# A vision tower's front on one core: four engine orders rewritten, the first two weight casts moved from GpSimd to ScalarE, hidden units and down projections cut into parts

## The chip, the cores and the metric

The kernel runs on one core of one Trainium2 chip. The metric is device time in microseconds of one execution; three runs of the kernel before gave 499.64, 500.20 and 502.29, so the median is 500.2 us. TensorE (PE), VectorE (DVE), ScalarE (ACT), GpSimd (POOL) and the DMA queue of SyncE (SP) each work through a list of their own, in order, and meet at semaphores.

## What is computed

32 images of 96x96 are cut into 36 patches, embedded to 256 channels and normalised, and two special tokens are put ahead. Then come an attention-like layer with a recurrence over the tokens and a mixture of eight experts, in which every expert takes its 1024 best tokens:

```python
h = _L0_tok_ref(x, ...)                                  # patches @ W + b, plus positions, layer norm
h = concat([cls_tok, h], axis=1)
h = h + attn(_layernorm(h))
h = h + ffn(_layernorm(h))

# attn: q, k, v = x @ W + b (8 heads of 64)
attn = softmax(einsum('bhd,bhd->bh', q_t, k_t) * scale)  # over the heads
state = decay * state + (1 - decay) * attn * v_t         # scan over the tokens
out = layernorm((q * states + sigmoid(q * aug)) @ Wo + bo)

# ffn
scores = softmax(xt @ wg)
top_scores, sel = top_k(scores.T, 1024)
h = silu(routed @ w1) * (routed @ w3)
out = zeros.at[sel].add(h @ w2)
```

## The kernel before, in words

The 1152 patch tokens are nine tiles of 128 rows, held in three chunks (0, 1, 2) of three tiles; chunk 0 also has the two special tokens as a tile of their own, so its blocks are 386 columns wide and those of the others 384. Products are made in float16 with a high and a low part: three matmuls for each product (lines 1207, 1208 and 1209). ScalarE makes the high part, VectorE the low part.

The kernel has a **front** and an **expert part**. The front takes each chunk through token embedding, two norms, q, k and v, softmax, scan, output projection, residual sum, gate, and through the first expert's hidden units, which are computed for chunk 0 and 1 while the later chunks are still in the scan. The expert part runs the remaining 22 chunk-expert pairs in a fixed order, the middle four experts in a loop; it starts with `hidden` of expert 0 on chunk 2, beside which a search for the 1024th best score runs.

In the front the order of work is a list of stage names for each engine: `PE_ORDER`, `ACT_ORDER`, `DVE_ORDER`, `POOL_ORDER` (lines 352 to 364). A name has a letter, a chunk and a part, as in `R12`: block R of chunk 1, channel tile 2. Every engine goes through its list and waits at each stage for the semaphores that the stage needs, so an early entry whose data is late holds up everything behind it on its engine. The letters:

- `F` a piece of the pixels (embedding of chunk 2 on PE); `A`, `B`, `C` first norm, centring, second norm; `T` transpose for q, k, v; `Q`, `q`, `k`, `v` the projections and their reads; `S`, `L`, `A` on PE logits, softmax and transpose of the weights; `U`, `W`, `E` weights and constants.
- `V` on PE spreads the attention weights, `R` on DVE is a scan block (lines 1132, 1137, 1139, 1144), `P` splits its result into high (ACT, 774) and low (DVE, 1148), `O` on PE projects it.
- `O`, `N`, `Z` on DVE: statistics of the projection (818), centring (1158), the residual sum (1165) and its statistics (818). GpSimd turns each set of statistics into a factor and a shift (574 to 579). `N` on ACT (723) writes the normalised tokens.
- `G` transposes those, `M` computes the gate logits (1495), `G` on DVE and `K` on ACT are its softmax, `X` scales and transposes the tokens for expert 0.
- `H` is one of four hidden units of a chunk for expert 0: two products on PE, silu on ACT (679), gate times value on DVE (1009), high part on ACT (689), low part on DVE (1033). `D` is the down projection of the chunk.
- `I` on POOL casts all weights of expert 0 or 1 to float16 (588), `J` on DVE makes one of six pieces of the low part (810, `wl<-wst,wh`). `T` on POOL adds a bias to the token tile `H` (599).

After the lists PE waits for the last tokens of chunk 2 (`xs_lo`), transposes the scores, and ACT copies them out (792 to 794); this is the hand-over to the expert part, and everything later hangs on it in one order.

Of the kernel before, what the change touches and what calls it, by code (L numbers as in the profile page):

```python
# [108 lines left out]
def vit_tower(nc, xT, cls_tok, tok_w, added, selectors, vectors, small, wqkv, wo, w13, w2, k16_in, cand_in,  # L109
              out_patch, out_spec):  # L110
    with ExitStack() as ctx:
# [240 lines left out]
        PE_ORDER = """F20 F21 T00 T01 Q00 Q01 S00 Q02 S01 T10 Q03 S02 T11 S03 q10 k10 A0 v10 V00 q11 k11 V01 v11 S10 q12 k12 V02  # L352
                   v12 S11 T20 O00 q13 k13 V03 v13 O01 S12 T21 S13 O02 O03 A1 q20 k20 V10 v20 q21 k21 v21 S20 q22 k22 V11
                   v22 G00 S21 G01 q23 k23 V12 O10 M0 v23 S22 O11 S23 V13 X00 O12 X01 O13 H00 H01 A2 V20 H02 H03 V21 G10 D0
                   O20 G11 M1 V22 O21 V23 X10 O22 X11 H10 O23 H11 H12 H13 D1 G20 G21 M2 X20 X21""".split()
        ACT_ORDER = """F2 W1 U0 U1 U2 B0 T00 T01 U3 E0 q00 v00 q01 v01 q02 B1 v02 T10 q03 v03 T11 L0 q10 A0 v10 B2 q11 v11 P00
                    q12 P01 v12 T20 q13 P02 v13 T21 P03 L1 A1 q20 v20 q21 v21 q22 N0 P10 v22 G00 G01 q23 P11 v23 K0 X0 P12
                    X00 X01 P13 L2 H00 A2 H01 N1 H02 P20 H03 G10 G11 P21 K1 X1 P22 X10 X11 P23 H10 H11 H12 N2 H13 G20 G21
                    K2 X2 X20 X21""".split()
        DVE_ORDER = """F10 A0 F11 B0 F20 C0 F21 W0 W1 U1 T00 T01 U2 A1 Q00 B1 C1 Q01 A2 B2 Q02 T10 C2 E0 Q03 T11 U3 L0 Q10  # L360
                    R00 Q11 R01 P00 Q12 T20 R02 P01 Q13 R03 P02 T21 P03 L1 J00 O0 N0 Q20 J01 Z0 Q21 R10 J02 P10 Q22 J03 R11
                    P11 Q23 G0 R12 J04 P12 X00 X01 R13 J05 P13 L2 O1 H00 N1 H01 Z1 H02 R20 H03 P20 R21 P21 G1 R22 P22
                    X10 X11 R23 P23 H10 J10 H11 J11 J12 O2 N2 H12 J13 Z2 J14 H13 J15 G2 X20 X21""".split()
# [282 lines left out]
        def _(act):  # L646
# [25 lines left out]
            def hidden(e, par, c, m):  # L672
                static = isinstance(e, int)
                w, j = width(c), e * NCH + c
                n, i = j * HK + m, c * HK + m
# [10 lines left out]
                act.wait_ge(t_ready, n + 1)  # L686
                if not static or j >= 2:
                    act.wait_ge(dn_mm, j - 1)
                A.activation(Hh[:, (par + c) % 2, m, 0:w], Tt[:, m % 2, 0:w], ACT.Copy).then_inc(h_hi, 1)  # L689
# [114 lines left out]
        def _(dve):  # L804
# [196 lines left out]
            def hidden(e, par, c, m):  # L1001
                static = isinstance(e, int)
                w, j = width(c), e * NCH + c
                n, i = j * HK + m, c * HK + m
# [27 lines left out]
                dve.wait_ge(h_hi, n + 1)  # L1032
                V.tensor_tensor(Hl[:, (par + c) % 2, m, 0:w], Tt[:, m % 2, 0:w],  # L1033
# [597 lines left out]
```

## Time and profile before

| | us |
|---|---|
| median of three runs | 500.2 |
| the profiled execution | 500.72 |
| its span, first to last instruction | 498.9 |
| PE busy | 420.6 |
| DVE busy | 318.2 |
| ACT busy | 187.8 |
| POOL busy | 104.4 |
| PE busy from 290 to 480 us | 190.0 of 190 |
| PE busy from 80 to 208 us | 82.3 of 128 |
| mean granted TensorE clock | 0.929 |

The profiled execution took 500.72 us, of which 1.8 us lie outside the span; it stands 0.5 us above the median. Shares over the whole span mix two quite different parts: a front in which every engine has gaps, and an expert part in which PE has none for 190 us. A gap has the form [idle time <- what ended it]. The granted clock is one at 2.4 GHz and one half at 1.2 GHz; a mean between them says how long each held.

### The profile page before, as it was taken

The numbers are of one execution on the slowest core, as the hardware profiler recorded it, in microseconds if no ns is written. First come the engines' busy times: TensorE is split into PE (matmuls) and PEld (weight loads), VectorE is DVE, ScalarE is ACT, GpSimd is POOL, SyncE is SP. The second block draws the span as 40 slices with busy tenths as digits, with TensorE's granted clock in tenths as the row PEclk, the third lists the DMA queues.
The fourth block names the chain that finished last, engine by engine and source line by source line (L and its number), as shares of the span: only waits on it lengthen the run. The fifth ranks groups of instructions, "written<-read, shape, count | busy, mean of one in ns | idle before, by whom it ended". The sixth has DMA issues, their size and how long they took to land.

```text
span 498.9 us, 8098 instructions
## 1 busy us (share of the span) xinstructions
PE 420.6 (84%) x3026; PEld 284.6 (57%) x3026; DVE 318.2 (64%) x668; ACT 187.8 (38%) x372; POOL 104.4 (21%) x102
## 2 busy tenths in 40 slices
PE   7969979793658645567988899999999999999995
PEld 5846546462326324334655576676676676676774
DVE  4868789846654571289769758368468467564353
ACT  5557544532233312533224243343343443443321
POOL 1154323200100010050305705116205205200000
PEclk9999899785867876699999999999999999999998
DMA  8800600000000000050014400401203100000001
GB/s 293 332 1 1 252 1 2 0 1 0 0 1 0 2 0 0 4 175 1 2 54 172 175 1 14 163 1 62 112 0 121 52 0 0 1 1 2 1 33 69
DMA packets 7742, 26.24 MB, mean 53 GB/s; under 512 B 2030, under 2 KB 2510, under 8 KB 6558
## 3 DMA queue, kind: packets, MB, share of 16 engines
q1 hardware_dynamic: 7678, 25.82, 13.9%
q8 instruction: 20, 0.33, 0.3%
q14 instruction: 12, 0.10, 0.1%
q0 software_dynamic: 32, 0.00, 0.0%
HBM read 24.50 MB, written 1.32 MB: 52 GB/s over the span
## 4 chain that ended last, share of the span: by engine, by line
PE 58%; DVE 27%; ACT 6%; issue 5%; POOL 2%; DMA 1%; DVEq 0%; SPq 0%; ACTq 0%
PE bank L1207 18%; PE bank L1208 18%; PE bank L1209 18%; DVE front L1009 2%; DVE stats L818 2%; DVE front_weights L1033 2%; DVE front L1137 2%; DVE front L810 2%; DVE wl L810 1%; ACT Y L723 1%; DVE front L1139 1%; POOL rstd L575 1%; ACT front_weights L689 1%; PE bank L1495 1%; DVE front L1132 1%
## 5 line engine op out<-in xcount | busy, mean ns | idle before, releaser
L1009 DVE SCALAR_TENSOR_TENSOR front<-bank,front 128x384 f32<-128x384 f32 (+1 forms) x96 | 53.3, 555 | 92.5 <-PE bank L1209 81.3
L689 ACT ACTIVATE front_weights<-front 128x384 f16<-128x384 f32 (+1 forms) x96 | 50.3, 524 | 113.9 <-DVE front L1009 113.9
L1207 PE MATMUL bank<-front,wh 128*128 128x386 f16 (+1 forms) x256 | 84.7, 331 | 9.9 <-ACT front L679 6.2
L1207 PE MATMUL bank<-wh,front_weights 128*128 128x256 f16 x288 | 80.2, 278 | 13.6 <-DVE front_weights L1033 12.3
L1208 PE MATMUL bank<-front,wh 128*128 128x386 f16 (+1 forms) x256 | 84.7, 331 | 0.0
L1209 PE MATMUL bank<-front,wl 128*128 128x386 f16 (+1 forms) x256 | 84.3, 329 | 0.0
L1208 PE MATMUL bank<-wl,front_weights 128*128 128x256 f16 x288 | 80.0, 278 | 0.0
L1209 PE MATMUL bank<-wh,front_weights 128*128 128x256 f16 x288 | 80.0, 278 | 0.0
L1033 DVE TENSOR_TENSOR front_weights<-front,front_weights 128x384 f16<-128x384 f32 (+1 forms) x96 | 64.3, 669 | 23.5 <-ACT front_weights L689 22.8
L679 ACT ACTIVATE front<-bank 128x384 f32<-128x384 f32 (+1 forms) x96 | 46.0, 479 | 74.8 <-PE bank L1209 74.5
L610 POOL TENSOR_TENSOR odd_chunk<-y2T,front 128x384 f32<-128x384 f32 (+1 forms) x42 | 49.1, 1202 | 109.2 <-DMA front<-raw_rows_sp 40.4
L1207 PE MATMUL bank<-odd_chunk,wh 128*128 128x384 f16 x128 | 43.5, 340 | 4.6 <-DVE front L1009 3.4
L1207 PE MATMUL bank<-front_weights,front 128*128 128x256 f16 x94 | 28.1, 298 | 18.4 <-DVE front L1148 15.1
L1208 PE MATMUL bank<-odd_chunk,wh 128*128 128x384 f16 x128 | 43.5, 340 | 0.0
L1209 PE MATMUL bank<-odd_chunk,wl 128*128 128x384 f16 x128 | 43.4, 339 | 0.0
L1207 PEld LDWEIGHTS bank<-front,wh 128*128 128x128 f16 x256 | 24.9, 97 | 29.1 <-ACT front L679 7.0
L1207 PEld LDWEIGHTS bank<-wh,front_weights 128*128 128x128 f16 x288 | 28.7, 100 | 19.7 <-DVE front_weights L1033 13.5
L810 DVE SCALAR_TENSOR_TENSOR wl<-wst,wh 128x512 f16<-128x512 f32 x48 | 37.6, 785 | 0.0
L588 POOL TENSOR_SCALAR wh<-wst 128x3072 f16<-128x3072 f32 x8 | 22.3, 2792 | 63.0 <-PE bank L1209 63.0
L1209 PEld LDWEIGHTS bank<-front,wl 128*128 128x128 f16 x256 | 25.2, 98 | 17.6 <-issue 1.2
L574 POOL TENSOR_SCALAR var_eps<-mean 128x3 f32<-128x3 f32 (+1 forms) x12 | 5.7, 473 | 139.5 <-DVE mean L821 139.5
L1208 PEld LDWEIGHTS bank<-front,wh 128*128 128x128 f16 x256 | 25.1, 98 | 15.6 <-issue 0.9
(205 smaller groups left out, 702.6 us busy)
## 6 DMA issues: line engine op xcount, KB each, us to landing
wst<-w SPq DMA_DIRECT2D x8, 1024.0 KB, 4.8
wst<-w SPq DMA_DIRECT2D x8, 512.0 KB, 6.4
front<-score_rows SPq DMA_DIRECT2D x6, 576.0 KB, 6.3
front<-xT SPq DMA_DIRECT2D x4, 576.0 KB, 8.5
wst<-wqkv SPq DMA_DIRECT2D x1, 1536.0 KB, 14.1
front<-xT SPq DMA_DIRECT2D x3, 384.0 KB, 5.2
out_patch<-front SPq DMA_DIRECT2D x3, 384.0 KB, 2.4
wst<-tok_w SPq DMA_DIRECT2D x3, 256.0 KB, 4.5
```

The costliest lines, as they stand in the source:

```text
L588: G.tensor_scalar(wh[:, par], wst[:, par], SW, 0.0, ALU.mult, ALU.add).then_inc(ew_hi, 1)
L610: ins = G.tensor_tensor(X32[:, k, a:a + w], y2T[:, k, a:a + w], sB[:, par, a:a + w], ALU.mult)
L679: A.activation(sg[:, m % 2, 0:w], hidden_bank(static, e, i, 0)[:, 0:w], ACT.Silu, scale=1.0 / (SXS * SW)).then_inc(silu_ready, 1)
L689: A.activation(Hh[:, (par + c) % 2, m, 0:w], Tt[:, m % 2, 0:w], ACT.Copy).then_inc(h_hi, 1)
L810: return V.scalar_tensor_tensor(out=out, in0=src, scalar=scale, in1=hi, op0=ALU.mult, op1=ALU.subtract)
L818: steps.did(V.bn_stats(stats[:, i, :], src(i)))
L1009: V.scalar_tensor_tensor(out=Tt[:, m % 2, 0:w], in0=hidden_bank(static, e, i, 1)[:, 0:w], scalar=ST_ / (SXS * SW), in1=sg[:, m % 2, 0:w], ...
L1033: V.tensor_tensor(Hl[:, (par + c) % 2, m, 0:w], Tt[:, m % 2, 0:w], Hh[:, (par + c) % 2, m, 0:w], ALU.subtract).then_inc(h_lo, 1)
L1137: steps.then(V.tensor_tensor_scan(STt[:, a:a + B * SEG], DEC[:, a:a + B * SEG], U[:, a:a + B * SEG], 0.0, ALU.mult, ALU.add))
L1207: mm(out, ah, bh, start=start and i == 0, stop=False, skip_group_check=free)
L1208: mm(out, ah, bl, start=False, stop=False, skip_group_check=free)
L1209: ins = mm(out, al, bh, start=False, stop=stop and i == len(pairs) - 1, skip_group_check=free)
```

## The change

All four lists are written anew. Beside that four things change in the code:

- `POOL_ORDER` loses `I0` and `I1`; ScalarE makes the high parts of the weights of experts 0 and 1 instead, each in two halves (`I00`, `I01`, `I10`, `I11`). GpSimd keeps the casts for experts 2 to 7.
- `hidden` on ACT and DVE is cut in two, so that in the front the first half (`H`: silu, gate times value) and the second half (`h`: high and low part) are entries of their own, with other work between.
- On PE the down projection `D` and the second embedding piece of chunk 2, `F21`, are cut into single tiles (`D00` to `D12`, `F210` to `F212`).
- Two waits count anew, since there are two casts for each of the first two experts.

No product, norm or scan block is added or left out.

```diff
-        POOL_ORDER = "A0 C0 T0 A1 C1 A2 T1 C2 T2 I0 O0 I1 Z0 O1 Z1 O2 Z2".split()
+        POOL_ORDER = "A0 C0 A1 T0 C1 A2 T1 C2 T2 O0 Z0 O1 Z1 O2 Z2".split()
...
-                elif stage[0] == "I":
-                    weights_hi(c, c)
...
-            def hidden(e, par, c, m):
+            def gate_silu(e, par, c, m):
...
+            def hidden_hi(e, par, c, m):
+                static = isinstance(e, int)
+                w, j = width(c), e * NCH + c
+                n = j * HK + m
+                act.wait_ge(t_ready, n + 1)
+                if not static or j >= 2:
+                    act.wait_ge(dn_mm, j - 1)
+                A.activation(Hh[:, (par + c) % 2, m, 0:w], Tt[:, m % 2, 0:w], ACT.Copy).then_inc(h_hi, 1)
...
+                    gate_silu(0, 0, c, m)
+                elif stage[0] == "h":
+                    hidden_hi(0, 0, c, m)
+                elif stage[0] == "I":
+                    act.wait_ge(ew_in[c], 32)
+                    half = slice(m * EK * HID * 3 // 2, (m + 1) * EK * HID * 3 // 2)
+                    A.activation(wh[:, c, half], wst[:, c, half], ACT.Copy, scale=SW).then_inc(ew_hi, 1)
...
+            def hidden_lo(e, par, c, m):
+                w, n = width(c), (e * NCH + c) * HK + m
+                dve.wait_ge(h_hi, n + 1)
+                V.tensor_tensor(Hl[:, (par + c) % 2, m, 0:w], Tt[:, m % 2, 0:w],
+                                Hh[:, (par + c) % 2, m, 0:w], ALU.subtract).then_inc(h_lo, 1)
...
-                            dve.wait_ge(ew_hi, e + 2)
+                            dve.wait_ge(ew_hi, e + 4)
...
-                    dve.wait_ge(ew_hi, c + 1)
+                    dve.wait_ge(ew_hi, 2 * c + 1 + m // 3)
...
-            def down(e, par, c):
+            def down(e, par, c, tiles=range(TPC)):
...
-                for i in range(TPC):
+                for i in tiles:
...
-                    tok_piece(c, m)
+                    tok_piece(c, m, sl if len(stage) == 3 else sl[int(stage[3]):][:1])
```

What the lists do to an engine is seen in its program.

On GpSimd, from the bias add for chunk 2 to the first norms of the output projection (`mean20` to `mean30` are chunk 0's statistics), before:

```order
L599 TENSOR_TENSOR H<-H,vec 128x768
L588 TENSOR_SCALAR wh<-wst 128x3072
L574 TENSOR_SCALAR var_eps<-mean20 128x4
L575 TENSOR_TENSOR rstd20<-var_eps,minus_half 128x4
L588 TENSOR_SCALAR wh<-wst 128x3072
L574 TENSOR_SCALAR var_eps<-mean30 128x4
```

and after:

```order
L601 TENSOR_TENSOR H<-H,vec 128x768
L576 TENSOR_SCALAR var_eps<-mean20 128x4
L577 TENSOR_TENSOR rstd20<-var_eps,minus_half 128x4
L576 TENSOR_SCALAR var_eps<-mean30 128x4
L577 TENSOR_TENSOR rstd30<-var_eps,minus_half 128x4
```

The two casts of 3072 columns are gone from between the norms.

On ScalarE, from the silu of expert 0's first hidden unit on chunk 0 (`front<-bank2`) on; `Y<-H,shift31,rstd31` is `N1`, the normalised tokens of chunk 1, and `front<-front,half32` are the high parts `P` of chunk 2's scan blocks. Before:

```order
L679 ACTIVATE front<-bank2 128x386
L689 ACTIVATE front_weights<-front 128x386
L768 ACTIVATE attn_T<-bank3 16x384
L679 ACTIVATE front<-bank2 128x386
L689 ACTIVATE front_weights<-front 128x386
L723 ACTIVATE Y<-H,shift31,rstd31 128x256 x3
L679 ACTIVATE front<-bank2 128x386
L689 ACTIVATE front_weights<-front 128x386
L774 ACTIVATE front<-front,half32 128x384
L679 ACTIVATE front<-bank2 128x386
L689 ACTIVATE front_weights<-front 128x386
L777 ACTIVATE y2T<-bank7 128x384 x2
```

and after:

```order
L688 ACTIVATE front_weights<-front 128x386
L784 ACTIVATE front<-odd_chunk,half32 128x384
L678 ACTIVATE front<-bank2 128x386
L778 ACTIVATE attn_T<-bank3 16x384
L688 ACTIVATE front_weights<-front 128x386
L678 ACTIVATE front<-bank2 128x386
L688 ACTIVATE front_weights<-front 128x386
L678 ACTIVATE front<-bank2 128x386
L688 ACTIVATE front_weights<-front 128x386
L784 ACTIVATE front<-front,half32 128x384 x3
L733 ACTIVATE Y<-H,shift31,rstd31 128x256 x3
L784 ACTIVATE front<-front,half32 128x384
```

`N1` stood between the second and the third hidden unit; now all four units and three of chunk 2's `P` stand ahead of it, and the transposed gate inputs (`y2T`) stand behind the last `P`.

On VectorE, in the hidden units of chunk 1 (`L1009`, `L1033`, after: `L1024`, `L1031`); `mean22`, `mean32` are the statistics of chunk 2. Before:

```order
L1009 SCALAR_TENSOR_TENSOR front<-bank6,front 128x384
L1033 TENSOR_TENSOR front_weights<-front,front_weights 128x384
L810 SCALAR_TENSOR_TENSOR wl<-wst,wh 128x512 x2
L818 BN_STATS stats<-bank4 128x6 x2
L818 BN_STATS stats<-bank5 128x6
L821 BN_AGGR mean22<-stats 128x2 x3
L1158 SCALAR_TENSOR_TENSOR Y<-bank4,mean22,vec 128x256 x2
L1158 SCALAR_TENSOR_TENSOR Y<-bank5,mean22,vec 128x256
L1009 SCALAR_TENSOR_TENSOR front<-bank6,front 128x384
L1033 TENSOR_TENSOR front_weights<-front,front_weights 128x384
L810 SCALAR_TENSOR_TENSOR wl<-wst,wh 128x512
L1165 SCALAR_TENSOR_TENSOR H<-Y,rstd22,H 128x256 x3
```

and after:

```order
L1189 SCALAR_TENSOR_TENSOR H<-Y,rstd22,H 128x256 x3
L834 BN_STATS stats<-H 128x6 x3
L837 BN_AGGR mean32<-stats 128x2 x3
L826 SCALAR_TENSOR_TENSOR odd_chunk<-bank7,odd_chunk 128x384 x2
L1024 SCALAR_TENSOR_TENSOR front<-bank6,front 128x384
L1031 TENSOR_TENSOR front_weights<-front,front_weights 128x384
L1024 SCALAR_TENSOR_TENSOR front<-bank6,front 128x384
L1031 TENSOR_TENSOR front_weights<-front,front_weights 128x384
L1024 SCALAR_TENSOR_TENSOR front<-bank6,front 128x384
L1031 TENSOR_TENSOR front_weights<-front,front_weights 128x384
L1024 SCALAR_TENSOR_TENSOR front<-bank6,front 128x384
L1031 TENSOR_TENSOR front_weights<-front,front_weights 128x384
```

Chunk 2's norm and residual sum stood among the four units of chunk 1; now they end ahead of them, and the low parts of expert 1's weights (`wl`) stand behind them.

## Rows read from the trace of the kernel before

**Rows 1.** Busy time by stretch: PE, PEld, DVE, ACT, POOL (instructions), granted clock, DMA share, GB/s.

```profile
core 0: us, PE busy (x) PEld busy (x) DVE busy (x) ACT busy (x) POOL busy (x), PEclk, DMA share, GB/s
...
80.00:125.00 45.00, 32.86 (x185) 20.82 (x183) 32.40 (x74) 17.67 (x32) 6.91 (x7) 0.76 0.00 1
125.00:166.00 41.00, 27.45 (x163) 16.85 (x161) 21.55 (x49) 12.19 (x25) 2.64 (x6) 0.80 0.00 0
166.00:208.00 42.00, 21.95 (x117) 13.36 (x117) 18.63 (x45) 12.08 (x22) 3.13 (x6) 0.73 0.00 1
...
290.00:480.00 190.00, 190.00 (x1439) 133.05 (x1438) 111.08 (x189) 71.29 (x158) 41.09 (x28) 1.00 0.10 35
```

**Rows 2.** Waits of DVE from 80 to 210 us: total us, times, longest.

```profile
DVE mx L826 <- PE bank L1495: 12.3, 3, 9.0
DVE front L1009 <- ACT front L679: 10.5, 5, 4.0
DVE front L1148 <- ACT front L774: 9.3, 5, 5.4
DVE odd_chunk L810 <- ACT odd_chunk L787: 5.7, 3, 2.4
DVE front_weights L1033 <- ACT front_weights L689: 4.7, 8, 0.6
DVE front L1009 <- PE bank L1209: 3.8, 2, 2.3
DVE front L810 <- ACT front L787: 3.3, 1, 3.3
DVE sm L831 <- ACT ex L780: 2.7, 3, 2.2
```

**Rows 3.** Timeline of DVE, 57 to 86 us: start, us, operation [idle before <- releaser].

```profile
57.43 0.17 DVE L1122 TENSOR_TENSOR sp_state<-bank,front 128x8 f32<-128x8 f32 x1 [1.09 <-PE bank L1448]
...
60.84 1.93 DVE L1144 SCALAR_TENSOR_TENSOR front<-front 128x386 f32<-128x386 f32 x1
...
63.86 2.39 DVE L1137 TENSOR_TENSOR_SCAN front<-front 128x416 f32<-128x416 f32 x1
...
70.12 0.56 DVE L810 SCALAR_TENSOR_TENSOR front<-bank,front 128x384 f16<-128x384 f32 x1 [1.41 <-ACT front L736]
...
79.10 0.18 DVE L826 TENSOR_REDUCE mx<-bank 128x3 f32<-128x24 f32 x1
...
85.30 2.58 DVE L810 SCALAR_TENSOR_TENSOR wl<-wst,wh 128x512 f16<-128x512 f32 x1
```

**Rows 4.** Timeline of POOL, 60 to 88 us.

```profile
60.12 2.23 POOL L599 TENSOR_TENSOR H<-H,vec 128x768 f32<-128x768 f32 x1 [7.16 <-ACT Y L723]
62.32 3.06 POOL L588 TENSOR_SCALAR wh<-wst 128x3072 f16<-128x3072 f32 x1
...
84.60 2.75 POOL L588 TENSOR_SCALAR wh<-wst 128x3072 f16<-128x3072 f32 x1
```

**Rows 5.** Timeline of ACT, 7 to 17 us: two pixel casts of 768 and 1152 columns.

```profile
7.32 0.84 ACT L656 ACTIVATE front<-front 128x768 f16<-128x768 f32 x1 [0.52 <-DMA front<-xT]
...
15.87 1.16 ACT L656 ACTIVATE front<-front 128x1152 f16<-128x1152 f32 x1 [1.61 <-DMA front<-xT]
```

**Rows 6.** Timeline of DVE, 107 to 214 us.

```profile
107.20 0.19 DVE L826 TENSOR_REDUCE mx<-bank 128x4 f32<-128x32 f32 x1 [2.75 <-PE bank L1495]
...
190.47 0.56 DVE L1009 SCALAR_TENSOR_TENSOR front<-bank,front 128x384 f32<-128x384 f32 x1 [3.71 <-ACT front L679]
...
192.09 0.69 DVE L810 SCALAR_TENSOR_TENSOR wl<-wst,wh 128x512 f16<-128x512 f32 x1
201.74 0.18 DVE L826 TENSOR_REDUCE mx<-bank 128x3 f32<-128x24 f32 x1 [8.96 <-PE bank L1495]
...
207.71 0.56 DVE L810 SCALAR_TENSOR_TENSOR odd_chunk<-bank,odd_chunk 128x384 f16<-128x384 f32 x1 [1.69 <-ACT odd_chunk L787]
...
213.03 0.56 DVE L1009 SCALAR_TENSOR_TENSOR front<-bank,front 128x384 f32<-128x384 f32 x1 [3.87 <-PE bank L1209]
```

More of the change, by code:

```diff
@@ L338, in then @@
                 self.wait()
[L352 to L363, printed above, removed]
@@ L364, in vit_tower @@
-        POOL_ORDER = "A0 C0 T0 A1 C1 A2 T1 C2 T2 I0 O0 I1 Z0 O1 Z1 O2 Z2".split()
+        PE_ORDER = """F20 T00 T01 F210 Q00 F211 Q01 F212 S00 Q02 S01 T10 Q03 S02 T11 S03 q10 A0 k10 V00 v10 q11 k11 V01 v11
+                   S10 q12 k12 O00 V02 v12 S11 T20 q13 k13 O01 V03 v13 S12 T21 O02 S13 O03 A1 q20 k20 V10 v20 q21 k21 v21
+                   S20 q22 k22 V11 v22 S21 q23 G00 k23 G01 V12 M0 v23 O10 S22 O11 S23 V13 X00 O12 X01 H00 H01 O13 A2 H02
+                   V20 H03 V21 D00 O20 V22 D01 O21 V23 D02 O22 G10 O23 G11 M1 X10 X11 H10 H11 H12 H13 G20 D10 G21 D11 M2
+                   D12 X20 X21""".split()
@@ new lines, in vit_tower @@
+        ACT_ORDER = """F2 W1 U0 U1 U2 B0 T00 T01 q00 v00 U3 q01 v01 E0 B1 q02 v02 T10 q03 v03 T11 L0 q10 A0 v10 B2 q11 P00
+                    v11 q12 P01 v12 T20 q13 I00 P02 v13 T21 I01 P03 L1 A1 q20 v20 q21 v21 q22 N0 P10 G00 G01 q23 v22 P11 K0
+                    v23 X0 P12 X00 L2 X01 H00 h00 P13 H01 A2 h01 H02 h02 H03 h03 P20 P21 P22 N1 P23 G10 G11 K1 X1 X10 X11
+                    H10 h10 H11 h11 N2 H12 h12 H13 h13 G20 G21 I10 K2 X2 X20 X21 I11""".split()
+        DVE_ORDER = """F10 A0 F11 B0 F20 C0 A1 W1 F21 W0 T00 T01 U1 U2 Q00 B1 C1 Q01 A2 E0 B2 Q02 C2 T10 Q03 T11 U3 L0 Q10
+                    R00 Q11 P00 R01 Q12 P01 R02 T20 Q13 P02 R03 T21 P03 L1 O0 N0 Q20 Z0 Q21 R10 Q22 P10 R11 J00 Q23 P11 G0
+                    R12 J01 P12 X00 L2 X01 J02 J03 R13 H00 P13 h00 H01 J04 h01 O1 H02 N1 h02 R20 H03 J05 h03 R21 P20 R22
+                    P21 Z1 R23 P22 P23 O2 N2 G1 Z2 X10 X11 H10 h10 H11 h11 H12 h12 H13 h13 G2 J10 X20 J11 X21 J12 J13 J14
+                    J15""".split()
@@ L680, in hidden @@
                              scale=1.0 / (SXS * SW)).then_inc(silu_ready, 1)
+            def hidden_hi(e, par, c, m):
[6 more added lines that the diff above has]
+                A.activation(Hh[:, (par + c) % 2, m, 0:w], Tt[:, m % 2, 0:w], ACT.Copy).then_inc(h_hi, 1)
+            def hidden(e, par, c, m):
+                static = isinstance(e, int)
+                n, i = (e * NCH + c) * HK + m, c * HK + m
+                gate_silu(e, par, c, m)
                 for ahead, piece in token_pieces(static, e, i):
@@ L685, in hidden @@
                     tokens_hi(1 - par if ahead else par, piece)
[L686 to L689, printed above, removed]
+                hidden_hi(e, par, c, m)
                 if static and n == 19:
@@ L1011, in hidden @@
                                        op1=ALU.mult).then_inc(t_ready, 1)
+            def hidden_lo(e, par, c, m):
[3 more added lines that the diff above has]
+                                Hh[:, (par + c) % 2, m, 0:w], ALU.subtract).then_inc(h_lo, 1)
+            def hidden(e, par, c, m):
+                static = isinstance(e, int)
+                n, i = (e * NCH + c) * HK + m, c * HK + m
+                gated(e, par, c, m)
                 if static:
@@ L1031, in hidden @@
                         weights_lo(1 - par, i - 6)
[L1032 to L1034 removed]
+                hidden_lo(e, par, c, m)
                 if static:
@@ L1180, in _ @@
                 elif stage[0] == "H":
-                    hidden(0, 0, c, int(stage[2]))
+                    gated(0, 0, c, m)
+                elif stage[0] == "h":
+                    hidden_lo(0, 0, c, m)
             def unit(e, par, c):
@@ L1301, in down @@
                                        free=True)
+                if TPC - 1 not in tiles:
+                    return
                 if c == 0:
@@ L1362, in _, with tok_piece @@
                 mm(bank[7][:, 0:P], zero16[:], zero16[:], start=True, stop=True)
-            def tok_piece(c, i):
+            def tok_piece(c, i, slots=None):
                 if c == 0:
@@ L1368, in tok_piece @@
                 pe.wait_ge(px_lo, px_pieces_until(c - 1) + i + 1)
-                for s in slots_of(c):
+                slots = slots_of(c) if slots is None else slots
+                for s in slots:
                     if s:
@@ L1378, in tok_piece @@
                     pe.wait_ge(added_lo, 1)
-                    for s in slots_of(c):
+                    for s in slots:
                         mm(tok_out(s), selector[0:RALL, s * P:(s + 1) * P], add_hl[:], start=False, stop=True,
@@ L1500, in _ @@
                 elif stage[0] == "D":
-                    down(0, 0, c)
+                    down(0, 0, c, (m,))
                 elif stage[0] == "X":
```

10 lines of the change are left out of this document (3 added, 7 removed).

## The prediction, made before the result was known

> **What bounds the kernel now.** I read the busy time by stretch first. From 290 to 480 us PE is busy for 190.0 of 190 us at full clock [rows 1]: no change of the front's order can shorten that part, only start it earlier. In the three stretches from 80 to 208 us PE is busy for 32.86, 27.45 and 21.95 us of 128, at a granted clock of 0.73 to 0.80, and DVE for 32.40, 21.55 and 18.63 us, 72.6 us in all [rows 1]. No engine is full there: the front is bound by waits that go round between DVE, ACT and PE. So I read next what DVE waits for: the eight largest groups from 80 to 210 us come to 52.3 us [rows 2]. DVE takes part in nearly every link of the chain (scan, low parts, norms, softmax, gate), so this list serves as the account: 129.2 us pass from chunk 1's softmax at 79.10 us to the end of the last token split at 207.71 + 0.56 = 208.27 us [rows 3, 6], and they are DVE's work plus those waits. After 208.27 the expert part follows in an order that the change doesn't touch; a gain at that hand-over is a gain of the whole, unless something else sets the pace behind it.
>
> **The change part by part.** I put each group of waits against the place that it has in the new lists.
>
> *Gate logits, 12.3 us in 3* [rows 2]. Two of these count: 2.75 us at 107.20 and 8.96 us at 201.74 [rows 6]. The first goes: PE now has M0 ahead of v23 and O10, and DVE comes to it later. The second is the chain from chunk 1's last low part through the down projection and two transposes to M2. Now one of the projection's three tiles stands behind M2, and one transpose ahead of the projection. It can't be under 3 (two tiles, a transpose and the logits are left) nor above 8.96; I take 6 for the group.
>
> *Gate times value, 10.5 us behind ACT's silu and 3.8 us behind PE* [rows 2]. The longest were 4.0 us and, at 190.47, 3.71 us [rows 2, 6]: ACT stood at N1 or N2, which waited for a residual sum that DVE had only just written, and the silu was queued behind it. N1 now stands behind all four units of chunk 0. N2 still stands between the second and the third unit of chunk 1, but DVE ends chunk 2's Z before these units, so N2 costs only its own run. Chunk 1's units in return follow each other with nothing between, and their first one starts on an idle PE. 14.3 become about 6.5 (bounds 3 and 11).
>
> *High part of the scan's result, 9.3 us in 5, longest 5.4* [rows 2]. The 5.4 us were P21 on ACT behind a gate transpose that PE had queued behind a whole down projection; in the new ACT list P20, P21 and P22 stand ahead of N1 and the gate inputs. 3.9 stay. New are P13, which ACT reaches only after h00, and P23 behind N1, about 1 each: 6 (4 to 9).
>
> *Tokens for expert 0, 5.7 in 3 and 3.3 in 1* [rows 2]. The 3.3 us are X01; chunk 1's softmax L2 now fills it. The others are round trips of a single PSUM bank between PE, ACT and DVE and stay: 5.
>
> *Low part behind the high part, 4.7 in 8, and the softmax's exponentials, 2.7 in 3* [rows 2]. Cutting H from h puts other work into chunk 0's four; chunk 1's four keep 0.6 each: 3. The exponential of K0 stood behind a read of v23 that PE hadn't made; now K0 comes ahead of it: 0.9.
>
> *New waits.* R22 needs V22, which PE has behind O20, which needs P20's low part that DVE has just made; and O2 stands right behind P23, whose projection it reads. The trace of before has no such place; the nearest rows are hand-overs of 0.6 and 3.9 us [rows 2]; 1.35 each, 2.7.
>
> That is 6 + 6.5 + 6 + 5 + 3 + 0.9 + 2.7 = 30.1 us of waits for 52.3: **22.2 us less**.
>
> *Casts taken from GpSimd.* The cast at 62.32 runs to 65.38, and a scan that was next at 63.86 took 2.39 us and ended only after it; the cast at 84.60 runs to 87.35, and the low-part piece issued at 85.30 took 2.58 us and ended 0.53 us after it [rows 3, 4]. So the two held DVE up by about 65.38 - 63.86 = 1.5 and 87.35 - 85.30 = 2.05 us. **2.05** belong to this stretch, 1.5 to the next paragraph but one. What they cost on ACT: 768 columns take 0.84 us and 1152 take 1.16 [rows 5], so 1536 take about 1.48 (an estimate along these two rows). Of four, I10 lies beside PE's work for M2: nothing, and up to 1.5 if M2 is early. I11 stands ahead of the copy of the scores at the hand-over: **0.5 lost** (0 to 1.5).
>
> *Low weight parts J12 to J15* move behind the last token split: 4 x 0.69 = **2.76** [rows 6]. What hides them is DVE's wait of 3.87 us for the first products of the expert part [rows 6]; without that cover they come back in full.
>
> *Before 79.10 us.* The scan's cast goes (1.5). The wait of 1.41 us for T20 goes, since R02 now fills it, and so does most of the 1.09 us of R00 behind V00, which PE has ahead of v10 [rows 3]; against that, k10 is behind the softmax's transpose. I00 and I01 stand on ACT ahead of P02 and P03: 2 x 1.48, of which I count 2 on the path. The pieces of chunk 2's embedding move behind the first chunk's transposes, which frees DVE's and GpSimd's early norms by some 2.5 us but puts PE's same work later; the two end level. 1.5 + 1.4 + 0.6 - 2 = 1.5; I take **1.0** (-1 to 2.5).
>
> One collision stays. T2's bias add at 60.12 runs to 62.35, and DVE's step at 60.84 took 1.93 us and ended only after it [rows 3, 4]: about 1.5 us lost. Now it falls on a P or R step, and by that row costs 1.5 as before. The Trainium skill (SBUF — State Buffer, section "SBUF: two separate sides") has the pair of ports that VectorE and GpSimd share as an exclusive lock, taken by whichever operation is first, the other fully blocked. The rows agree with that; by it the price would be anything up to the add's whole 2.23 us, and the gain up to 0.7 us smaller.
>
> Sum: 22.2 + 2.05 + 2.76 + 1.0 - 0.5 = **27.5 us**. From the profiled execution's own 500.72 us that leaves 473.2. That execution stands 0.5 us above the median of 500.2, so I say **473.0**.
>
> **The rivals.**
>
> *A third of the waits come back.* Each link goes DVE, ACT, PE, and a list made for certain durations slips where PE runs at half clock: in the new order PE has some 63 us of full-clock work (32.86 x 0.76 + 27.45 x 0.80 + 21.95 x 0.73 [rows 1]) in about 101 us. With 15 us of its own waits it needs a mean clock of 63 / 86 = 0.73, which is just what it had. For it: no slack. Against: DVE, not PE, stands at the end of most waits that go. If 8 to 15 of the 27.5 us come back: 481 to 488.
>
> *Slower: the clock.* If PE, cut into smaller pieces with waits between, stays at 1.2 GHz through the stretch, 63 us of work become 126; with 15 us of waits that is 141 for 129.2, which takes the whole gain and 12 us more: **512**. It decides from a mean clock of 63 / (129.2 - 15) = 0.55 down. Against it: the rows stand at 0.73 to 0.80 with longer gaps than the new order has. The Trainium skill (TensorE: Matmul & The Clock Gate, section "HAM oscillation — how this bites in real kernels") says that a kernel whose short bursts are parted by waits starts every burst at the low clock; the means between the two levels show that some bursts here do.
>
> *It does only what its words say.* If the order is as good as the old one and only the two casts count, 1.5 + 2.05 us less what ACT takes up: 498. The chain's waits behind N1, N2 and P21 speak against it.
>
> *Better.* All waits at their low bounds: about 7 us more, 466.
>
> **How the numbers follow.** Forecast (467 to 480): 0.66. A third comes back (481 to 488): 0.19. Casts alone: 0.04. Slower by the clock: 0.05. Better: 0.06. The range goes from the better case to the middle of the first rival: **465 to 484**. About 0.5% (2.5 us) is what a measurement of this kernel can tell from no change. Faster 0.93, same 0.02 (the edge of the casts-alone case), slower 0.05.
>
> **What would show it.** Right: the last token split of chunk 2 ends near 181 us; the waits of DVE up to there come to about 30 us; PE is still full and at full clock in the loop; the expert part from the hand-over on takes as long as before (290.4 us). The first unit of chunk 0 should come about 15 us earlier, the first of chunk 1 about 13. Wrong: a granted clock below 0.65 between 80 and 180 us; ACT standing for several us at N2, I10 or I11 with silus behind it; a wait of DVE for PE's V22 of 4 us or more; or a hand-over that is early while the search beside the expert part waits as long as is gained.

## The result and the profile after

The changed kernel takes **472.43 us** (median of four runs, 470.69 to 473.08), the kernel before, in the same comparison, 499.92: a ratio of **0.944**, 95% interval 0.939 to 0.949. The forecast was 473.0 in a range of 465 to 484. The profiled execution took 473.08 us with a span of 471.3; before it was 500.72 and 498.9.

Lines have moved. In the changed kernel the three matmuls of a product are L1233 to L1235, gate logits L1524, silu L678, gate times value L1024, the parts of a hidden unit L688 (ACT) and L1031 (DVE), those of the scan's result L784 and L1172, a scan block L1156 to L1168, token copies L797 and L826, norm statistics L834, ACT's weight cast L805.

Busy time by stretch, columns as in [rows 1], with the hand-over at about 180 us and the loop from 262:

```profile
80.00:125.00 45.00, 39.94 (x239) 24.45 (x239) 36.95 (x94) 21.60 (x41) 5.30 (x8) 0.89 0.00 1
125.00:166.00 41.00, 25.35 (x153) 16.58 (x153) 26.41 (x60) 14.05 (x26) 4.80 (x10) 0.75 0.00 1
166.00:180.00 14.00, 9.62 (x72) 7.24 (x72) 4.89 (x12) 7.57 (x14) 0.00 (x0) 1.00 0.00 0
...
262.00:452.00 190.00, 190.00 (x1439) 133.12 (x1438) 111.07 (x189) 71.51 (x157) 41.06 (x28) 1.00 0.10 35
```

The loop is as it was, 190.00 of 190 us and the same 1439 matmuls. In front of the hand-over DVE's work fills 68.3 of 100 us where it filled 72.6 of 128, and PE's 74.9 us stand where 82.3 stood: the same work, 64 and 63 us if each stretch is weighted with its clock, at a higher mean clock (64 / 74.9 = 0.86 for 63 / 82.3 = 0.77).

What DVE waits for from 75 to 182 us, columns as in [rows 2]:

```profile
DVE front L1024 <- PE bank L1235: 5.8, 5, 3.8
DVE front L1172 <- ACT front L784: 4.8, 5, 1.5
DVE mx L842 <- PE bank L1524: 4.5, 1, 4.5
DVE odd_chunk L826 <- ACT odd_chunk L797: 4.1, 3, 1.7
DVE front_weights L1031 <- ACT front_weights L688: 3.4, 5, 1.0
DVE front L1156 <- PE bank L1477: 2.1, 1, 2.1
DVE stats L834 <- PE bank L1235: 2.0, 1, 2.0
DVE front L1024 <- ACT front L678: 1.3, 1, 1.3
DVE sm L847 <- ACT ex L790: 1.1, 3, 0.5
DVE front L826 <- ACT front L797: 0.7, 1, 0.7
```

Less the 0.80 us of L1172 that lie ahead of L1, this is 29.0 us, two new waits (L1156, L834) among them, where the list of before came to 52.3 [rows 2]. The silu's 10.5 us are 1.3, the longest wait for a high part is 1.5 instead of 5.4, and of the gate's three waits M2's alone is left, with 4.46 for 8.96.

The timeline of DVE at the marks of the prediction: the softmaxes of chunk 0 (53.66) and 1 (80.07), P00, the first hidden unit of chunk 0 (114.54) and 1 (161.21), the two new waits (134.24, 147.75), M2, X21 and the first unit of the expert part:

```profile
53.66 0.18 DVE L842 TENSOR_REDUCE mx<-bank 128x4 f32<-128x32 f32 x1
...
58.23 0.62 DVE L1124 SCALAR_TENSOR_TENSOR odd_chunk<-bank,bk_s,odd_chunk 128x384 f32<-128x384 f32 x1 [2.80 <-PE bank L1235]
...
64.78 1.20 DVE L1172 SCALAR_TENSOR_TENSOR front<-front 128x386 f16<-128x386 f32 x1
...
80.07 0.18 DVE L842 TENSOR_REDUCE mx<-bank 128x3 f32<-128x24 f32 x1
...
114.54 0.56 DVE L1024 SCALAR_TENSOR_TENSOR front<-bank,front 128x386 f32<-128x386 f32 x1 [1.09 <-PE bank L1235]
...
134.24 0.56 DVE L1156 TENSOR_TENSOR front<-bank,front 128x384 f32<-128x384 f32 x1 [2.09 <-PE bank L1477]
...
147.75 1.10 DVE L834 BATCH_NORM_STATS2 stats<-bank 128x6 f32<-128x256 f32 x3 [2.04 <-PE bank L1235]
...
161.21 0.56 DVE L1024 SCALAR_TENSOR_TENSOR front<-bank,front 128x384 f32<-128x384 f32 x1 [3.81 <-PE bank L1235]
...
174.51 0.18 DVE L842 TENSOR_REDUCE mx<-bank 128x3 f32<-128x24 f32 x1 [4.46 <-PE bank L1524]
...
180.16 0.56 DVE L826 SCALAR_TENSOR_TENSOR odd_chunk<-bank,odd_chunk 128x384 f16<-128x384 f32 x1 [0.73 <-ACT odd_chunk L797]
...
185.08 0.56 DVE L1024 SCALAR_TENSOR_TENSOR front<-bank,front 128x384 f32<-128x384 f32 x1 [0.75 <-PE bank L1235]
```

The last token split ends at 180.72; it ended at 208.27 [rows 6]. That is 27.55 us earlier, and the span is 27.6 us shorter: from the hand-over to the end both kernels take 290.6 us, so nothing was given back behind it. Three marks of the kernel before that no row showed yet:

```profile
52.54 0.18 DVE L826 TENSOR_REDUCE mx<-bank 128x4 f32<-128x32 f32 x1
...
128.54 0.56 DVE L1009 SCALAR_TENSOR_TENSOR front<-bank,front 128x386 f32<-128x386 f32 x1 [2.28 <-PE bank L1209]
...
171.80 0.56 DVE L1009 SCALAR_TENSOR_TENSOR front<-bank,front 128x384 f32<-128x384 f32 x1 [1.30 <-ACT front L679]
```

Chunk 1's softmax comes 0.97 us *later* than before (80.07 against 79.10 [rows 3]); the stretch from there to the hand-over went from 129.17 to 100.65 us.

ACT's casts and the copy of the scores at the hand-over (timeline of ACT):

```profile
172.34 1.48 ACT L805 ACTIVATE wh<-wst 128x1536 f16<-128x1536 f32 x1
173.84 1.28 ACT L790 ACT_TABLE_LOAD   x1
175.13 0.22 ACT L790 ACTIVATE ex<-dd 128x24 f32<-128x24 f32 x1
...
180.02 1.47 ACT L805 ACTIVATE wh<-wst 128x1536 f16<-128x1536 f32 x1
181.40 0.27 ACT L808 ACTIVATE front_weights<-bank 72x128 f32<-72x128 f32 x1
```

A cast of 1536 columns takes 1.47 to 1.48 us, as estimated from two sizes [rows 5].

### The profile page after: what moved, and what is told of

The parts are those of the page before. It is cut to its first block, busy times and chain, and to the rows that moved or that the text cites. A ratio compares the mean times of both kernels' runs of the same rounds, so it can differ in the third digit from the quotient of the medians.

```text
span 471.3 us, 8112 instructions
## 1 busy us (share of the span) xinstructions
PE 416.6 (88%) x3026; PEld 284.3 (60%) x3026; DVE 314.9 (67%) x668; ACT 192.8 (41%) x376; POOL 97.7 (21%) x100
## 4 chain that ended last, share of the span: by engine, by line
PE 68%; DVE 19%; ACT 5%; issue 4%; DMA 1%; SPq 1%; POOL 0%; DVEq 0%; ACTq 0%
PE bank L1233 21%; PE bank L1234 21%; PE bank L1235 21%; DVE front L1024 2%; DVE front_weights L1031 2%; DMA front<-xT 1%; DVE stats L834 1%; DVE front L826 1%; PE bank L1457 1%; DVE wl L826 1%; DVE front L1161 1%; PE bank L1524 1%; DVE front L1163 1%; PE bank L1431 1%; DVE ge L989 1%
## 5 line engine op out<-in xcount | busy, mean ns | idle before, releaser
L1024 DVE SCALAR_TENSOR_TENSOR front<-bank,front 128x384 f32<-128x384 f32 (+1 forms) x96 | 53.3, 555 | 82.5 <-PE bank L1235 80.3
L688 ACT ACTIVATE front_weights<-front 128x384 f16<-128x384 f32 (+1 forms) x96 | 50.2, 523 | 112.2 <-DVE front L1024 112.2
L1233 PE MATMUL bank<-front,wh 128*128 128x386 f16 (+1 forms) x256 | 85.6, 334 | 7.2 <-DVE wl L826 2.4
L1234 PE MATMUL bank<-front,wh 128*128 128x386 f16 (+1 forms) x256 | 85.6, 334 | 0.0
L1233 PE MATMUL bank<-wh,front_weights 128*128 128x256 f16 x288 | 79.1, 275 | 7.0 <-DVE front_weights L1031 5.8
L1235 PE MATMUL bank<-front,wl 128*128 128x386 f16 (+1 forms) x256 | 85.1, 332 | 0.0
L1235 PE MATMUL bank<-wh,front_weights 128*128 128x256 f16 x288 | 79.1, 275 | 0.0
L1031 DVE TENSOR_TENSOR front_weights<-front,front_weights 128x384 f16<-128x384 f32 (+1 forms) x96 | 64.2, 669 | 22.2 <-ACT front_weights L688 21.4
L678 ACT ACTIVATE front<-bank 128x384 f32<-128x384 f32 (+1 forms) x96 | 46.0, 479 | 77.7 <-PE bank L1235 77.4
L610 POOL TENSOR_TENSOR odd_chunk<-y2T,front 128x384 f32<-128x384 f32 (+1 forms) x42 | 50.8, 1240 | 112.7 <-DMA front<-raw_rows_sp 45.0
L1233 PE MATMUL bank<-odd_chunk,wh 128*128 128x384 f16 x128 | 43.3, 338 | 2.5 <-DVE odd_chunk L826 1.2
L1235 PE MATMUL bank<-odd_chunk,wl 128*128 128x384 f16 x128 | 42.9, 335 | 0.0
L1233 PEld LDWEIGHTS bank<-front,wh 128*128 128x128 f16 x256 | 25.1, 98 | 26.4 <-issue 6.0
L1233 PE MATMUL bank<-front_weights,front 128*128 128x256 f16 x94 | 28.3, 301 | 9.5 <-DVE front L1172 6.9
L1235 PEld LDWEIGHTS bank<-front,wl 128*128 128x128 f16 x256 | 25.4, 99 | 18.0 <-issue 1.9
L1233 PEld LDWEIGHTS bank<-wh,front_weights 128*128 128x128 f16 x288 | 28.4, 99 | 12.7 <-DVE front_weights L1031 6.6
L826 DVE SCALAR_TENSOR_TENSOR wl<-wst,wh 128x512 f16<-128x512 f32 x48 | 35.5, 746 | 0.2 <-ACT wh L805 0.2
L1234 PEld LDWEIGHTS bank<-wl,front_weights 128*128 128x128 f16 x288 | 28.3, 98 | 4.3
L1235 PEld LDWEIGHTS bank<-wh,front_weights 128*128 128x128 f16 x288 | 28.4, 99 | 3.5
```

The costliest lines, as they stand in the source:

```text
L610: ins = G.tensor_tensor(X32[:, k, a:a + w], y2T[:, k, a:a + w], sB[:, par, a:a + w], ALU.mult)
L826: return V.scalar_tensor_tensor(out=out, in0=src, scalar=scale, in1=hi, op0=ALU.mult, op1=ALU.subtract)
L1024: V.scalar_tensor_tensor(out=Tt[:, m % 2, 0:w], in0=hidden_bank(static, e, i, 1)[:, 0:w], scalar=ST_ / (SXS * SW), in1=sg[:, m % 2, 0:w], ...
L1233: mm(out, ah, bh, start=start and i == 0, stop=False, skip_group_check=free)
L1234: mm(out, ah, bl, start=False, stop=False, skip_group_check=free)
L1235: ins = mm(out, al, bh, start=False, stop=stop and i == len(pairs) - 1, skip_group_check=free)
```

## The experiments

The theory: there is no less work; the waits of DVE for ACT and PE went, since early list entries with late data moved back, and every wait on DVE in the front sets the end. Rivals: the gain is GpSimd's casts; or PE's clock, to which the next section comes back. Differences below are taken between ratios to the kernel before, times 500 us; each ratio's interval is 1 to 3.5 us to either side, so a difference between two of these kernels is known to some 3 us (4 for the two halves of the lists). Those of 3.4 and 3.5 us below are only just clear of that. Each trace is one execution, and its time can lie some 2.5 us beside the median of its kernel.

**The casts alone.** The lists of before, except that ACT makes the four casts:

```diff
-        POOL_ORDER = "... T2 I0 O0 I1 Z0 O1 Z1 O2 Z2".split()
+        POOL_ORDER = "... T2 O0 Z0 O1 Z1 O2 Z2".split()
```

> All four lists as in the kernel before, with the changed kernel's code: each H is followed at once by its h, the tiles of D and F21 stand side by side, and ScalarE makes the casts of experts 0 and 1 (I00 behind q13, I01 behind T21, I10 behind X01, I11 behind P13). Theory (the gain of 27.5 us is the new order, the casts are a small part): 1.5 + 2.05 us of collisions go, some 2 us of ScalarE come, so 496 to 499 us. Rival (the casts on GpSimd held the front up): 485 us or less.

Measured: 496.95 us, ratio 0.993 (0.990 to 0.995), 3.6 us faster, as the theory has it. Its waits of DVE from 80 to 210 us are those of before [rows 2], so the other 24 us came with the order:

```profile
DVE mx L842 <- PE bank L1524: 12.7, 3, 9.6
DVE front L1024 <- ACT front L678: 10.5, 5, 4.0
DVE front L1172 <- ACT front L784: 9.2, 5, 5.3
```

**The casts back on GpSimd, in the new order.** ACT's list loses its four.

```diff
-        POOL_ORDER = "... T2 O0 Z0 O1 Z1 O2 Z2".split()
+        POOL_ORDER = "... T2 I0 O0 I1 Z0 O1 Z1 O2 Z2".split()
```

> The changed kernel with the casts of experts 0 and 1 back on GpSimd, where the kernel before has them (I0 behind T2, I1 between chunk 0's two norms). Theory (each move is worth little in either order): two collisions with VectorE of 1.5 and 2.05 us come back, the waits of P02 and P03 behind I00 and I01 and the 0.5 us of I11 go, so 471 to 475 us. Rival (the new order leaves VectorE no gaps, so that every collision counts in full): 476 us or more.

Measured: 475.75 us, ratio 0.951 (0.947 to 0.956), 3.5 us slower than the change, a little over what was expected. POOL and DVE of this kernel (its lines are two higher):

```profile
65.48 3.07 POOL L590 TENSOR_SCALAR wh<-wst 128x3072 f16<-128x3072 f32 x1
...
85.74 2.75 POOL L590 TENSOR_SCALAR wh<-wst 128x3072 f16<-128x3072 f32 x1
```

```profile
66.51 2.91 DVE L1163 TENSOR_TENSOR_SCAN front<-front 128x416 f32<-128x416 f32 x1
...
86.45 3.50 DVE L1191 SCALAR_TENSOR_TENSOR H<-Y,rstd,H 128x256 f32<-128x256 f32 x4
```

A scan that takes 1.02 us elsewhere took 2.91, the residual sum, 1.66 in the changed kernel, took 3.50, and both end after the cast. The Trainium skill (SBUF — State Buffer, section "SBUF: two separate sides") calls the port pair that the two engines share a lock and not a split; the trace agrees, since the cast at 85.74 still took the 2.75 us of [rows 4]. How the 3.5 us come about is not shown, though: the traced execution is the fastest of the four (473.31 us), and in it X21 starts at 180.42, only 0.26 us later than in the changed kernel.

**Which half of the lists.** One kernel has before's lists up to chunk 1's softmax and the new ones behind it; the other the new lists up to the first hidden units of chunk 0 and before's behind them (casts on ACT in both).

```diff
-        PE_ORDER = """F20 T00 T01 F210 Q00 F211 Q01 F212 S00 ... q10 A0 k10 V00 v10 ... A1 q20 ...
+        PE_ORDER = """F20 F210 F211 F212 T00 T01 Q00 Q01 S00 ... q10 k10 A0 v10 V00 ... A1 q20 ...
```

> The changed kernel with the lists of the kernel before up to chunk 0's last logits (L1 on VectorE, A1 on TensorE and ScalarE, T2 on GpSimd), the casts I00 and I01 staying where the changed kernel has them. Theory (the new front loses about 2 us because k10 waits behind the transpose A0 and then runs at 1.2 GHz; everything behind it is shifted as a whole): the softmax of chunk 0's second part (L1) starts at 77.5 to 79 us instead of 80.07, the whole takes 470 to 472 us, 1 to 2.5 less than the changed kernel. Rival (the new front is needed for what comes after it): 474 us or more.

```diff
-        DVE ... O1 H02 N1 h02 R20 H03 J05 h03 R21 P20 R22 P21 Z1 R23 P22 P23 O2 N2 G1 Z2 X10 X11 H10 h10 ...
+        DVE ... O1 J05 N1 Z1 H02 h02 R20 H03 h03 P20 R21 P21 G1 R22 P22 X10 X11 R23 P23 H10 h10 J10 ...
-        ACT ... X01 H00 ...
+        ACT ... X01 I10 I11 H00 ...
```

> The changed kernel up to expert 0's first two hidden units of chunk 0, and behind them the lists of the kernel before (N1 and Z1 ahead of chunk 2's scan blocks, N2 and Z2 among chunk 1's hidden units, whole down projections), I10 and I11 behind X01 on ScalarE. Theory (this stretch gave about half the gain: 79.7 us before, 66.2 after): about 13 us of the gain go, 483 to 488 us. Rival (the old tail only waited because the middle came late; ahead of time it runs as well): 475 us or less.

Measured: old front 471.45 us, ratio 0.944 (0.937 to 0.950), no difference to the change that can be told; old tail 489.88, ratio 0.978 (0.972 to 0.984), 17 us slower, 1.9 us more than the expected bracket allows. With the old tail two waits of before are back, from 80 to 210 us:

```profile
DVE mx L842 <- PE bank L1524: 10.2, 2, 9.6
DVE front L1024 <- ACT front L678: 10.2, 4, 4.0
```

So some 17 of the 27 us lie behind chunk 0's first hidden units. This run has ACT's casts I10 and I11 ahead of these units, but the first of them comes at 113.75 and not later than the 114.54 of the changed kernel. Which entries of the tail (N1, N2, the whole projections, P21) give how much of the 17 us is shown below for D1 alone. The new order up to L1 is worth nothing that can be told. In the old front chunk 1's softmax came at 79.90, missing the 77.5 to 79 expected, though L0 to L1 took 24.5 us against 26.4: its L0 came late, at 55.36 (see the last section). "Casts alone" has 24.5 us there too (54.56 to 79.09), and before had 26.6 (52.54 to 79.10): in these traces the casts' move gained 2.0 us in this stretch, and the new order gave 1.9 back.

**Keys of chunk 1 first.** Up to A0 PE has q10 alone, so it stood idle 1.77 us with k10 undone, and DVE then waited 2.80 for k10 (58.23, above). PE in the changed kernel:

```profile
55.59 0.58 PE L1470 MATMUL bank<-k,attn_hl 2*16 2x2 f16 x4 [1.77 <-DVE attn_hl L826]
```

```diff
-        PE_ORDER = """... q10 A0 k10 V00 v10 ...
+        PE_ORDER = """... q10 k10 A0 V00 v10 ...
```

> The changed kernel with k10 ahead of the transpose A0 on TensorE, as in the kernel before; nothing else differs. Theory (A0 ahead of k10 makes TensorE wait 1.8 us with k10 undone, and k10 then runs at half clock behind it): the stretch from chunk 0's first softmax (53.66 us) to the next one (80.07 us), 26.4 us in the changed kernel and 24.5 with the old front, comes to 24.5 to 25.2 us; the whole takes 1 to 2 us less than the changed kernel. Rival (the two casts on ScalarE in front of P02 and P03 set that stretch): 26 us or more, no change of the whole.

Measured: 469.26 us, ratio 0.937 (0.933 to 0.941), 3.4 us faster than the change, more than the 1 to 2 us expected. From 56 to 66 us, first the changed kernel, then this one:

```profile
56.00:66.00 10.00, 10.00 (x50) 4.99 (x49) 5.95 (x13) 5.68 (x10) 1.81 (x1) 0.71 0.71 294
```

```profile
56.00:66.00 10.00, 9.43 (x67) 5.99 (x67) 7.88 (x16) 6.08 (x11) 1.81 (x1) 1.00 0.72 300
```

The granted clock stays at 1.00 where it was 0.71, 67 matmuls stand where 50 were, and from L0 to L1 it takes 23.2 us (53.71 to 76.91) instead of 26.4, also less than expected. One swap was thus worth 3.2 us in its stretch; before had this very order of the three.

**The down projection whole.** All three tiles of D1 ahead of M2, and ahead of both transposes, as before:

```diff
-        ... H13 G20 D10 G21 D11 M2 D12 X20 X21""".split()
+        ... H13 D10 D11 D12 G20 G21 M2 X20 X21""".split()
```

> The changed kernel with chunk 1's down projection in one piece again and ahead of the gate transposes of chunk 2, as in the kernel before (D10 D11 D12 G20 G21 M2). Theory (the third tile and the first transpose stand between the last low part and the gate logits, and VectorE waits for these): the wait for M2 grows from 4.5 us to 6.5 to 9 us, the whole comes to 475 to 477 us. Rival (chunk 2's norm, not the projection, set that wait before): 473 us or less.

Measured: 476.44 us, ratio 0.951 (0.947 to 0.955), 3.4 us slower than the change and inside the theory's bracket; M2's wait grew from 4.46 us by 3.42:

```profile
177.79 0.18 DVE L842 TENSOR_REDUCE mx<-bank 128x3 f32<-128x24 f32 x1 [7.88 <-PE bank L1524]
```

**The first gate late.** M0 and K0 behind what they were moved ahead of:

```diff
-        PE ... V12 M0 v23 O10 ...        ACT ... P11 K0 v23 X0 ...
+        PE ... V12 O10 M0 v23 ...        ACT ... P11 v23 K0 X0 ...
```

> The changed kernel with chunk 0's gate logits M0 behind O10 on TensorE, and its exponential K0 behind the read of v23 on ScalarE, as in the kernel before. Theory (M0 and K0 cost VectorE the 2.75 and 2.15 us that the kernel before shows there): two waits of 2 to 3 us each come back, the whole takes 475 to 478 us. Rival (other work took their place and the chain runs elsewhere): 474 us or less.

Measured: 471.86 us, ratio 0.942 (0.938 to 0.946), no difference that can be told: the theory missed. DVE:

```profile
100.27 0.18 DVE L842 TENSOR_REDUCE mx<-bank 128x4 f32<-128x32 f32 x1
...
102.55 0.19 DVE L847 TENSOR_REDUCE sm<-ex 128x4 f32<-128x32 f32 x1 [1.88 <-ACT ex L790]
```

M0's wait did not come back, since DVE now reaches it late. K0's did, and the first hidden unit came at 116.98 instead of 114.54. But R22's wait for V22 fell from 2.1 to 1.5 us and the statistics' for O23 from 2.0 to 0.9, and X21 came at 180.46 against 180.16. So 1.7 of these 2.4 us were returned at the very places named as new waits. Why these two waits got shorter is not shown: PE may have had more time for V22 and O23, but "k10 first" has the same 1.5 and 0.9 us and no late unit.

**The cut of the hidden units undone** for chunk 0:

```diff
-        DVE ... H00 P13 h00 H01 J04 h01 O1 H02 N1 h02 R20 H03 J05 h03 ...
+        DVE ... H00 h00 P13 H01 h01 J04 O1 H02 h02 N1 R20 H03 h03 J05 ...
```

> The kernel after, but with the two halves of chunk 0's four hidden units put back together on ScalarE and VectorE (H00 h00, H01 h01, H02 h02, H03 h03 with nothing between them on VectorE; on ScalarE h01 ahead of A2). Theory (the cut removes one exchange with ScalarE per unit of about 1.05 us: 0.55 for the copy and the hand-over both ways): VectorE waits about 1.0 us ahead of each of the four low halves, 4.2 us in all where the changed kernel waits 1.1 and 1.0 in the same places, so the first unit to the end of h03 is 1.5 to 2.5 us longer, and the time 473.5 to 475. Rival (the units wait for TensorE's products, which come at half clock, and VectorE's wait only changes its name): the waits for gate and value fall by what the low halves' grow, and the time stays within 471 to 473.

Measured: 473.77 us, ratio 0.946 (0.943 to 0.950), no difference that can be measured, and X21 at the same 180.16. DVE's waits from 75 to 182 us:

```profile
DVE front L1024 <- PE bank L1235: 5.1, 4, 3.9
DVE front_weights L1031 <- ACT front_weights L688: 4.7, 8, 0.6
...
DVE front L1172 <- ACT front L784: 3.9, 4, 1.5
```

The low parts wait 4.7 us in 8 again, as in [rows 2], where the changed kernel waits 3.4; but gate times value waits 0.7 less for PE and P 0.9 less. The wait only changed its name: the rival is right in the trace. The time does not decide, since the median lies in the theory's bracket, 0.8 us above the rival's, and both are within the interval.

**Filler.** The first unit of chunk 1 waits 3.81 us for products at half clock. To raise the clock ahead of it, nine matmuls of zeros by 512 columns, into a free bank, around X10 and X11:

```diff
-        ... M1 X10 X11 H10 ...
+        ... M1 Y14 X10 Y13 X11 Y12 H10 ...
```

> The changed kernel with nine matmuls of zeros (512 columns each, into a PSUM bank that is free there) in TensorE's gaps around X10 and X11, ahead of the first hidden unit of chunk 1; they feed nothing. Theory (that unit starts at 1.2 GHz because TensorE idled before it, and this costs about 2 us at the head of a chain without slack): its products end 1.5 to 2 us sooner after X11, the hand-over comes 1.5 to 2 us earlier, the whole 470 to 471.5 us. Rival (the clock is not what that chain waits for, or the zeros delay X10 and X11): no earlier hand-over, or a later one by up to 1.5 us.

Measured: 470.82 us, ratio 0.939 (0.935 to 0.943), not told apart from the change. From 148 to 161 us, first the changed kernel, then this one:

```profile
148.00:157.00 9.00, 3.90 (x22) 2.59 (x20) 6.63 (x25) 4.45 (x9) 2.62 (x6) 0.64 0.01 2
157.00:161.00 4.00, 3.53 (x12) 1.74 (x13) 0.41 (x1) 1.61 (x2) 0.00 (x0) 0.53 0.00 0
```

```profile
148.00:157.00 9.00, 7.55 (x30) 3.42 (x30) 5.70 (x19) 4.58 (x8) 2.49 (x6) 0.59 0.01 2
157.00:161.00 4.00, 4.00 (x18) 2.06 (x17) 0.56 (x1) 0.87 (x2) 0.00 (x0) 0.65 0.00 0
```

PE was busy 7.55 of 9 us where it had been 3.90, yet the clock stood at 0.59 and 0.65 (0.64 and 0.53 without filler) and H10 waited 4.03 us. The 1.2 us by which its hand-over is earlier were there already at L1 (78.94 against 80.07). From L1 to X21 both kernels take 100.0 to 100.1 us. The time is in the theory's bracket, but not by its mechanism, and why this work did not lift the clock stays open.

**Three moves together.** k10 first, V22 ahead of O20, and the casts I00 and I01 in two of ACT's idle places behind L1:

```diff
-        PE ... D00 O20 V22 D01 ...     ACT ... q13 I00 P02 v13 T21 I01 P03 L1 A1 q20 v20 ...
+        PE ... D00 V22 O20 D01 ...     ACT ... q13 P02 v13 T21 P03 L1 I00 A1 q20 I01 v20 ...
```

> The run with chunk 1's keys ahead of the attention's products, and two more moves: VectorE's block R22 waited 2.1 us for V22, which TensorE had put behind O20, so V22 now stands ahead of O20; and ScalarE's casts I00 and I01 (1.47 us each), which held P02 and P03 back by 0.35 and 0.70 us, go to two places where ScalarE waited 1.6 and 1.7 us (behind L1 and behind q20). Theory (each wait on VectorE here sets the end): from L0's start to L1's 22.2 us where the run without these two moves took 23.2; the wait ahead of R22 falls to about 0.5 us; the start of X21 2.0 to 2.6 us earlier counted from L0, that is about 118.0 us behind it where it was 120.5, and a time of 466.5 to 468. Rival (what is gained before D1 is given back to O20 to O23, which the last norm waits for): the wait of the statistics for O23 grows by as much as R22's falls, X21 comes 119.5 us behind L0 or later and the time is 468.5 or more.

Measured: 467.51 us, ratio 0.933 (0.929 to 0.937): 5.8 us faster than the change and the best here, but not told apart from k10 first alone. Its waits of DVE from 75 to 182 us:

```profile
DVE front L1024 <- PE bank L1235: 6.4, 4, 4.1
...
DVE stats L834 <- PE bank L1235: 2.5, 1, 2.5
```

R22's wait is gone from the list, but the statistics wait 2.5 us for O23 where "k10 first" waits 0.9, and X21 comes 122.1 us behind L0 (52.26 to 174.33), 1.6 us more than there. That is what the rival expects (though not with this time, which it put at 468.5 or more), but it is not shown to be its doing: the trace of "k10 first" is the fastest of its five executions (467.01 us, median 469.26), and from 135 to 148 us its granted clock was 0.89 where this kernel's was 0.63. The casts' new place did not pay either: P03's wait fell, from 0.70 to 0.22 us, but L0 to L1 took 23.9 us (52.26 to 76.12) where 22.2 were expected and "k10 first" took 23.2. The traced execution is in the theory's bracket only because its L0 came 1.5 us earlier.

## Why the prediction was right, step by step

Sum of the steps: 27.5 us forecast, 27.55 at the hand-over. That the two agree to 0.05 us is luck: terms that were off by up to 2 us cancelled. That the order is what counts, and that the gain lies in DVE's waits, was right.

- **What bounds it**: right. A gain at the hand-over was a gain of the whole, 290.6 us behind it in both (the prediction's 290.4 is a slip: 498.9 - 208.27 = 290.6).
- **Waits, 22.2 us less**: 23.3. Gate logits 4.5 (forecast 6), gate times value 5.8 + 1.3 = 7.1 (6.5), high part 4.8 - 0.80 = 4.0 (6), tokens 4.1 + 0.7 = 4.8 (5), low parts and exponentials 3.4 + 1.1 = 4.5 (3.9), new waits 2.1 + 2.0 = 4.1 (2.7). The mis-sized terms: the gate and P were too high, since M2's chain fell to 4.46 and P13 and P23 cost 1.1 and 1.0 but the old links fell further; the new waits were 1.4 too low, for their 1.35 us each lay well under the middle of the two rows that the prediction names for them, 0.6 and 3.9 us (the latter stands in [rows 6], not [rows 2]). Of the reasons, the cut of D1 with the transpose ahead of it is shown (3.4 us), the cut of chunk 0's units showed no gain, and M0's place does not count by itself. The places of N1, N2 and P21 were tested only together, in the old tail.
- **Casts, 2.05, and J12 to J15, 2.76**: together 4.8 forecast. The stretch lost 28.52 us, so 28.52 - 23.3 = 5.2 are left for them, and DVE's busy time from L1 to X21 fell by 4.6 (72.8 to 68.2). The four J end at 183.4 under the wait for the expert part's first products: the first unit comes 4.36 us behind the hand-over, before 4.76 [rows 6].
- **I11, 0.5 lost**: nothing. It ran to 181.49, and the copy of the scores started 1.24 us behind X21 (181.40), where it was 1.27 with the casts on GpSimd and no I11. I10 ended at 173.82, and the exponential behind it made DVE wait 0.48, the other two 0.29 and 0.30.
- **Before 79.10 us, 1.0 gained**: this step failed; L1 came 0.97 later. The prediction noted that k10 now stood behind the softmax's transpose, and gave it no price. It costs 3.2 us: an idle PE, a clock of 0.71, a wait of 2.80. The casts I00 and I01 cost 0.35 + 0.80 us on DVE, not 2. T2's add took 0.64 us (1.20 for 0.56 at 64.78), not 1.5. L0 to L1 thus gained 0.15 us, and L0 itself came 1.12 us later. That last part is not shown to be the order: the executions traced here have L0 at 52.26 to 53.71 with the new order and at 52.54 to 55.36 with that of before.
- **Rivals**: "casts alone" gave 3.6 us of the 27.5. The mean clock never came near 0.55 (0.89, 0.75, 1.00; from 148 to 161 us it was 0.61, below the 0.65 that was named as a sign of being wrong), and the first rival's 0.73, which was to leave no slack, became 0.86. H10's first products ran almost wholly at half clock (a mean of 0.53 from 157 to 161 us); whether this is why the first unit of chunk 1 came 10.6 us earlier and not 13 is not shown, as the filler did not lift it. Chunk 0's came 14.0 earlier (forecast 15).
- **PE's clock as the cause**: no run sets the clock by itself, but the traces narrow it down. From L1 to X21 "casts alone" took 125.1 us at a mean granted clock of 0.78 and the old tail 116.1 at 0.79, so the order counts at an equal clock. Three kernels with the same lists there took 100.1 us at 0.85 (the change), 98.9 at 0.90 (old front) and 97.3 at 0.89 (k10 first). By these, the rise from 0.77 to 0.85 would be worth some 2 to 5 us of the 28.5 (an estimate), and part of that rise may itself come from the shorter gaps.
